# Direct rows ahead of the transformed products in a quantized residual block: the order of work on every engine, and the second weights prepared piece by piece

## The chip, the core and the metric

The kernel runs on one core of a Trainium2 chip. The metric is the device time of one execution in microseconds. All five engines of the core work: TensorE (PE in the profile), VectorE (DVE), ScalarE (ACT), GpSimd (POOL) and SyncE (SP), which here only issues DMAs.

## What is computed

A residual block on 32 images of 128 channels, 56 x 56 pixels, in float32: a 3x3 convolution with weights quantized to 3 bits, batch normalization with the statistics of the whole batch, ReLU, a second such convolution and normalization, the input added, and a ReLU.

```python
wc = clip(w / alpha_s, -4, 3); wq = round(wc) * alpha_s      # w1 and w2, 128 x 128 x 3 x 3
out = conv3x3(x, wq1)                                        # x: 32 x 128 x 56 x 56, padding 1
out = relu(batchnorm(out, gamma1, beta1))                    # mean and variance over batch, rows, columns
out = conv3x3(out, wq2)
out = relu(batchnorm(out, gamma2, beta2) + x)
```

The mean and variance need all 32 images of a convolution, so the kernel has two phases of 32 images ("steps" g = 0 to 63) with a full stop between them, and a tail that normalizes, adds the input and stores.

## The kernel before, in words

The 128 channels are the partitions. Each image is split by rows. Rows 0 to 35 go through a Winograd transform over rows in 9 tiles of 4 output rows: VectorE forms six transformed row sets (`make_qp`, `make_v`), TensorE multiplies each by three weights (`products`, six products m0 to m5 of 504 pixels each, PSUM banks 0 to 5), and VectorE combines the six results into output rows (`first_difference`, `second_difference`, `second_sum`, `rows_out`). Rows 36 to 55 are convolved directly in three chunks (`chunk`, 9 taps; chunks 0 and 2 share bank 6, chunk 1 has bank 7). Every matmul operand is split into a high part (a copy rounded to the matmul type, by ScalarE: `hi_pairs`, `hi_direct`) and a low part (the rest: VectorE's `lo_of_pair` and `lo_direct`, GpSimd's `lo_of_pairs`), and every matmul runs once for each. The planes that hold these parts are single: those of the direct rows can be written again only when the image's last chunk is done.

ScalarE also copies products out (`take_m`), copies chunks out with their sums (`take_chunk`), and squares the outputs for the variance (`square`). VectorE adds an image's sums into the totals (`add_totals`). At the end of a phase `batchnorm_affine` turns the totals into a scale and an offset; in phase 2, ScalarE applies them with a ReLU in two parts to each image before it is convolved (`relu`).

Each engine runs its own program in a fixed order, written out by hand; engines meet only through counting semaphores, and a wait holds everything behind it on its engine. In each step TensorE runs `products(g)` and then the chunks of g (`convolve`, L881). ScalarE's and VectorE's `step(g)` (L497, L707) handle image g's results and prepare image g + 1.

The weights become integers on VectorE (`clip_taps`, `round_taps`, `integer_taps`), then sums of taps (`sum_taps`, six operations), are transposed by TensorE into PSUM (21 blocks of 128 x 128) and copied out by ScalarE (`take_weights`). For the first weights this stands at the start. For the second it is interleaved in images 1 to 5, and TensorE transposes all 21 blocks between images 4 and 5 and waits until they are copied out.

SBUF holds ten images. SyncE's queue loads and spills the others in order. At the end of phase 2 it loads the residual input into buffers that lie over the planes and the first weights, each after its last reader: buffer 2 after the last low parts, 3 and 4 (the planes of the transformed rows) after the last product, 5 (the direct planes and some of the sums) after the last chunk and row, 6 over the second weights. The tail then runs image by image: VectorE scales and adds, ScalarE applies the ReLU and issues the store, and the next loads follow.

Of the kernel before, what the change touches and what calls it, by code (L numbers as in the profile page):

```python
# [20 lines left out]
SLOTS = 10  # L21
# [6 lines left out]
def residual_block(nc, x, w1, alpha1, gamma1, beta1, w2, alpha2, gamma2, beta2, out):  # L28
# [22 lines left out]
    RELU_PARTS = [(0, WINO + 1), (WINO + 1, H)]  # L51
# [7 lines left out]
    SQUARES = [(WINO, H), (0, WINO // 2), (WINO // 2, WINO)]  # L59
    NSQ = len(SQUARES)  # L60
# [16 lines left out]
    with ExitStack() as ctx:  # L77
# [16 lines left out]
        def placed(name, n, dt, start):  # L94
# [31 lines left out]
        w_int = [slots[:, SLOTS - 2, W + k * C * SUMS // 2:W + (k + 1) * C * SUMS // 2].bitcast(BF16)  # L126
                 for k in range(2)]
# [61 lines left out]

        def two_of_four(p, r0, first):  # L190
            rows = slot(p, r0, r0 + WINO).rearrange("c (r n) -> c r n", n=4 * W)
            return rows[:, :, first * W:(first + 2) * W]
# [35 lines left out]
        W_LOTS = [(0, 8), (8, 16), (16, SUMS)]  # L228
        W_BANK = [5, 0]

        def w_bank(k, h):
            return psum[:, W_BANK[k] + h, :].bitcast(BF16)

# [11 lines left out]
        def sum_taps(k, link):  # L245
# [4 lines left out]
            def stt(out, in0, scalar, in1):  # L250
                return nc.vector.scalar_tensor_tensor(out=out, in0=in0, scalar=scalar, in1=in1,
                                                      op0=ALU.mult, op1=ALU.add)
            link(stt(b, g2, 1.0, g0))
            link(stt(d, g2, 4.0, g0))
            link(stt(a, g1, 1.0, b))
            link(stt(b, g1, -1.0, b))
            link(stt(c, g1, 2.0, d))
            stt(d, g1, -2.0, d).then_inc(w_int_ready[k], 1)
# [20 lines left out]
        def _(sp):  # L279
# [8 lines left out]
            top = (WINO + 1) * W  # L288
            sp.dma_start(slot(0, 0, WINO + 1), xi[0, :, 0:top]).then_inc(x0_top_landed, 16)
            sp.dma_start(slot(0, WINO + 1, H), xi[0, :, top:PIX]).then_inc(x0_rest_landed, 16)  # L290
# [5 lines left out]
            def phase1_load(m, b, old=None, lot=None):  # L296

                sp.wait_ge(v_ready, (m - 2) * PAIRS + PAIRS)
                if isinstance(m, int) and m == SLOTS - 2:
                    sp.wait_ge(wT_ready, 2 * 6)  # L300
# [61 lines left out]
            last_step = STEPS - 1  # L362
# [7 lines left out]
            sp.wait_ge(lo_ready, last_step * LO + 1)  # L370
            sp.wait_ge(pool_lo_ready, STEPS * PLO)
            load_residual(2)

# [26 lines left out]
        def _(pool):  # L400
# [14 lines left out]
            def lo_of_pairs(g):  # L415
                for k in (1, 2):
                    pool.wait_ge(hi_ready, g * HI + (k + 1))  # L417
# [12 lines left out]
        def _(act):  # L430
# [3 lines left out]
            def take_weights(k):  # L434
                def take(first, end, h, plane, scale):
                    n = end - first
                    nc.scalar.activation(wT[k][:, first:end, :],
                                         w_bank(k, h)[:, plane * C:(plane + n) * C].rearrange("c (t o) -> c t o", o=C),
                                         ACT.Copy, scale=scale).then_inc(wT_ready, 1)

                act.wait_ge(transposed, 3 * k + 1)
                take(0, 8, 0, 0, SCALE)
                take(9, 12, 0, 0, SCALE / 4)
                act.wait_ge(transposed, 3 * k + 2)
                take(8, 9, 1, 0, SCALE)
                take(12, 18, 1, 1, -SCALE / 6)
                take(18, 19, 1, 7, SCALE / 24)
                act.wait_ge(transposed, 3 * k + 3)
                take(19, 24, 2, 0, SCALE / 24)

            def hi_pairs(g):
                for k in range(PAIRS):
# [26 lines left out]
            def square(g, p, b, phase, part):  # L479
                r0, r1 = SQUARES[part]  # L480
                if not (isinstance(g, int) and g * NSQ + part == 0):
                    act.wait_ge(squared, g * NSQ + part)
                if part == 0:
                    act.wait_ge(evac_done, g * NC + NC)
                else:
                    act.wait_ge(rows_ready, g * RR + RR)
                col = SUM_COLS + part
                nc.scalar.activation(squares[:, 0:(r1 - r0) * W], slot(p + SLOTS, r0, r1), ACT.Square,  # L488
# [8 lines left out]
            def step(g, p, b, phase, first=False, second=False, last=False, relu_next=None):  # L497
# [12 lines left out]
                if not last:  # L510
                    hi_pairs(g + 1)
                if relu_next is not None:
                    relu_next()
                for j in range(NC - 1):
                    take_chunk(g, p, b, j)

            def finish_phase(g, p, b, phase):
                take_chunk(g, p, b, NC - 1)
                for part in range(NSQ):
                    square(g, p, b, phase, part)  # L520


            take_weights(0)
            hi_pairs(0)
            act.wait_ge(x0_rest_landed, 16)
            step(0, 0, 0, 0, first=True)
            step(1, 1, 1, 0, second=True)
            for n in range(2, 5):
                step(n, n, n % 2, 0)
            take_weights(1)  # L530
            step(5, 5, 1, 0)
            with act.Fori(3, (IMAGES - 2) // 2) as i:
                for b in range(2):
                    step(i * 2 + b, i * 2 + b, b, 0)
            step(IMAGES - 2, IMAGES - 2, 0, 0)
# [390 lines left out]
```

## Time and profile before

| what | us |
|---|---|
| median of 3 runs (lowest, highest) | 1493.2 (1492.6, 1494.61) |
| profiled execution, its own time | 1492.18 |
| its span, first to last instruction | 1490.3 |
| phase 1, first product to last matmul | 24.0 to 596.8 |
| phase 2, first product to last matmul | 615.1 to 1179.4 |
| tail, to the end | 1179.4 to 1490.3 |
| TensorE, VectorE, ScalarE, GpSimd busy | 1134.6, 1128.4, 854.7, 298.5 |

Busy times are sums over the three stages, which have different limits, so they are to be read stage by stage. In a timeline, a number in brackets is the time in which the engine was idle before the instruction and what ended that; "x6" is a group of equal instructions in a row, with the time from the first start to the last end. Starts of neighbouring instructions of one engine overlap a little, so distances from start to start are the cost of one in a run. A matmul's own duration is longer than its distance to the next, since matmuls are pipelined.

### The profile page before, as it was taken

How to read it: one execution, taken by the hardware profiler on the slowest of the kernel's cores; microseconds unless marked ns; L12 is line 12 of the kernel's file. 1: busy time of each engine (PE TensorE's matmuls, PEld its weight loads, DVE VectorE, ACT ScalarE, POOL GpSimd, SP SyncE). 2: the span in 40 equal slices, each digit the busy share in tenths (PEclk: the TensorE clock that was granted, in tenths of full speed). 3: DMA queues.
4: the chain of work that ended last, by engine and by line, in shares of the span. 5: the costliest groups of instructions: out<-in, count | busy, mean ns of one | idle time of the engine just before them, and what ended most of it. 6: DMA issues, size and time to landing. Idle time of an engine off the chain costs nothing.

```text
span 1490.3 us, 18967 instructions
## 1 busy us (share of the span) xinstructions
PE 1134.6 (76%) x5802; PEld 1031.6 (69%) x5802; DVE 1128.4 (76%) x1626; ACT 854.7 (57%) x1263; POOL 298.5 (20%) x147
## 2 busy tenths in 40 slices
PE   3999999999999999599999999999999600000000
PEld 2998999999999999499999999999999600000000
DVE  7998888888888885798888888888888452322324
ACT  3555555555665554677777777777777352222234
POOL 3222222222222221322222222222222000000000
PEclk9999999999999999799999999999999855555555
DMA  4354555444442210022244555444230699999999
GB/s 164 135 197 151 193 188 195 190 172 172 172 179 108 101 43 0 1 87 87 86 172 183 194 188 195 188 172 172 86 129 33 231 414 431 430 429 429 430 430 408
DMA packets 28101, 296.88 MB, mean 199 GB/s; under 512 B 3888, under 2 KB 3888, under 8 KB 4784
## 3 DMA queue, kind: packets, MB, share of 16 engines
q1 hardware_dynamic: 22608, 245.25, 41.7%
q10 hardware_dynamic: 5472, 51.38, 8.1%
q8 instruction: 9, 0.15, 0.0%
q14 instruction: 12, 0.10, 0.0%
HBM read 174.59 MB, written 122.03 MB: 199 GB/s over the span
## 4 chain that ended last, share of the span: by engine, by line
issue 65%; DMA 17%; POOL 14%; DVE 1%; ACT 1%; POOLq 1%; ACTq 0%; DVEq 0%
POOL v_lo L418 14%; DMA slots<-conv_spill 11%; DMA out<-slots 4%; DMA xbuf<-in_x 3%; DVE slots L821 1%; ACT slots L576 1%; POOLq L423 0%; POOLq L417 0%; POOLq L77 0%; POOLq L418 0%; ACTq L580 0%; DVE tiny L748 0%; DVE affine L750 0%; DVE affine L751 0%; POOL ident L404 0%
## 5 line engine op out<-in xcount | busy, mean ns | idle before, releaser
L418 POOL TENSOR_TENSOR v_lo<-v_rows,v_hi 128x1008 fp32r<-128x1008 f32 x128 | 296.2, 2334 | 831.2 <-ACT v_hi L457 831.2
L875 PE MATMUL conv_psum<-d_hi,w1T 128*128 128x398 f32 (+2 forms) x864 | 284.6, 333 | 0.0
L875 PE MATMUL conv_psum<-d_hi,w2T 128*128 128x398 f32 (+2 forms) x864 | 284.6, 333 | 0.0
L875 PE MATMUL conv_psum<-d_lo,w1T 128*128 128x398 f32 (+2 forms) x864 | 283.3, 332 | 0.0
L875 PE MATMUL conv_psum<-d_lo,w2T 128*128 128x398 f32 (+2 forms) x864 | 283.3, 332 | 0.0
L855 PE MATMUL conv_psum<-v_hi,w2T 128*128 128x512 f32 x576 | 227.9, 396 | 18.3 <-DVE v_lo L643 18.3
L855 PE MATMUL conv_psum<-v_hi,w1T 128*128 128x512 f32 x576 | 229.2, 398 | 10.4 <-DVE v_lo L643 5.5
L488 ACT ACTIVATE squares<-slots,minus_shift 128x1008 bf16 (+3 forms) x192 | 225.0, 1172 | 8.4 <-ACT squares L488 2.9
L855 PE MATMUL conv_psum<-v_lo,w1T 128*128 128x512 f32 x576 | 229.2, 398 | 0.0
L855 PE MATMUL conv_psum<-v_lo,w2T 128*128 128x512 f32 x576 | 228.2, 396 | 0.0
L821 DVE SCALAR_TENSOR_TENSOR slots<-slots,affine,xbuf 128x3136 f32<-128x3136 f32 (+1 forms) x30 | 97.4, 3265 | 151.1 <-DMA slots<-conv_spill 146.9
L576 ACT ACTIVATE slots<-slots,affine 128x3136 f32<-128x3136 f32 (+1 forms) x34 | 93.6, 2754 | 202.8 <-DVE slots L821 202.0
L476 ACT ACTIVATE slots<-conv_psum 128x392 f32 (+3 forms) x192 | 91.5, 476 | 194.9 <-PE conv_psum L875 194.9
L457 ACT CAST v_hi<-v_rows 128x1008 fp32r<-128x1008 f32 x192 | 185.9, 1029 | 9.6 <-DVE v_rows L630 6.5
L648 DVE TENSOR_TENSOR d_lo<-slots,d_hi 128x1176 fp32r<-128x1176 f32 x64 | 88.6, 1385 | 125.1 <-ACT d_hi L462 125.1
L875 PEld LDWEIGHTS conv_psum<-d_lo,w1T 128*128 128x128 f32 x864 | 162.8, 188 | 1.3
L875 PEld LDWEIGHTS conv_psum<-d_lo,w2T 128*128 128x128 f32 x864 | 162.8, 188 | 1.3
L875 PEld LDWEIGHTS conv_psum<-d_hi,w2T 128*128 128x128 f32 x864 | 162.4, 188 | 1.4
L875 PEld LDWEIGHTS conv_psum<-d_hi,w1T 128*128 128x128 f32 x864 | 162.4, 188 | 1.3
L462 ACT CAST d_hi<-slots 128x1176 fp32r (+1 forms) x64 | 75.5, 1180 | 131.4 <-PE conv_psum L875 131.4
L606 DVE SCALAR_TENSOR_TENSOR q_rows<-slots 128x2016 f32 (+1 forms) x64 | 144.2, 2253 | 4.2 <-ACT slots L494 4.2
L855 PEld LDWEIGHTS conv_psum<-v_hi,w2T 128*128 128x128 f32 x576 | 109.1, 189 | 42.2 <-DVE v_lo L643 18.5
(75 smaller groups left out, 1509.0 us busy)
## 6 DMA issues: line engine op xcount, KB each, us to landing
conv_spill<-slots SPq DMA_DIRECT2D x44, 1568.0 KB, 6.1
slots<-conv_spill SPq DMA_DIRECT2D x44, 1568.0 KB, 10.9
slots<-in_x SPq DMA_DIRECT2D x31, 1568.0 KB, 8.9
out<-slots ACTq DMA_DIRECT2D x30, 1568.0 KB, 11.5
xbuf<-in_x SPq DMA_DIRECT2D x28, 1568.0 KB, 52.1
xbuf_w<-in_x SPq DMA_DIRECT2D x4, 1568.0 KB, 51.9
out<-slots ACTq DMA_DIRECT2D x4, 784.0 KB, 10.8
slots<-in_L_conv_w SPq DMA_DIRECT2D x2, 576.0 KB, 9.8
```

The costliest lines, as they stand in the source:

```text
L418: nc.gpsimd.tensor_tensor(pair_window(1, k), pair_rows(k), pair_window(0, k).bitcast(F32), ALU.subtract).then_inc(pool_lo_ready, 1)
L457: nc.scalar.copy(pair_window(0, k), pair_rows(k)).then_inc(hi_ready, 1)
L462: nc.scalar.copy(window(d_plane[0], 0, D_ROWS), rows_of(slot(p + SLOTS, WINO - 1))).then_inc(hi_ready, 1)
L476: nc.scalar.activation(rows_of(slot(p + SLOTS, r0, r1)), bank_rows(CHUNK_BANK[j], r1 - r0), ACT.Identity, accum_out=sums[b][:, col:col + 1 ...
L488: nc.scalar.activation(squares[:, 0:(r1 - r0) * W], slot(p + SLOTS, r0, r1), ACT.Square, bias=minus_shift[:, phase:phase + 1], accum_out=s ...
L576: nc.scalar.activation(z, z, ACT.Relu, bias=affine[:, 1, 1:2]).then_inc(final_ready, 1)
L606: return nc.vector.scalar_tensor_tensor(out=out, in0=in0, scalar=scalar, in1=in1, op0=ALU.mult, op1=ALU.add)
L648: nc.vector.tensor_tensor(window(d_plane[1], 0, D_ROWS), rows_of(slot(p, WINO - 1)), window(d_plane[0], 0, D_ROWS).bitcast(F32), ALU.subtr ...
L821: nc.vector.scalar_tensor_tensor(out=z, in0=z, scalar=affine[:, 1, 0:1], in1=xbuf[b][:, r0 * W:r1 * W], op0=ALU.mult, op1=ALU.add).then_in ...
L855: last = nc.tensor.matmul(bank_run(M_BANK[k], TILES), w[:, M_WEIGHT[k] + kw, :], run(v_plane[half], k * TILES, (k + 1) * TILES, kw - 1), s ...
L875: last = nc.tensor.matmul(bank_run(CHUNK_BANK[j], r1 - r0), w[:, kh * 3 + kw, :], run(d_plane[half], r0 - WINO + 1, r1 - WINO + 1, kw - 1) ...
```

## The change

On all engines the direct rows of an image now come before its transformed rows. TensorE runs the chunks of g and then `products(g)`. ScalarE copies the high part of the direct rows of g + 1 at the head of `step(g)`, and copies out chunks 0 and 1 of g + 1 at its end; VectorE makes the low part of the direct rows of g + 1 ahead of `make_v(g + 1)`. The ReLU parts and the two loads of the first image are swapped and cut at row 35. For the first image TensorE transposes nine blocks as soon as the integer taps exist, starts on the direct rows, and transposes the other twelve after the first chunk. `add_totals` stands ahead of the low part; the last two output rows change places, and the squares of the transformed rows follow in two parts as their rows are ready. VectorE's work on the second weights is spread over images 0 to 8, one operation to an image; TensorE transposes them in three lots between the chunks and the products of images 10, 11 and 12, all into bank 7, and ScalarE copies a lot out in the same step. The integers of the second weights lie in the end of the second weights' own arena. At the end of phase 2, the load of buffer 5 is issued ahead of those of 3 and 4.

```diff
-    RELU_PARTS = [(0, WINO + 1), (WINO + 1, H)]
+    RELU_PARTS = [(WINO - 1, H), (0, WINO - 1)]
...
-        W_LOTS = [(0, 8), (8, 16), (16, SUMS)]
-        W_BANK = [5, 0]
+        W_LOTS = [[(0, 8), (8, 9), (9, 17), (17, SUMS)], [(0, 8), (8, 16), (16, SUMS)]]
+        W_BANK = [[0, 1, 2, 3], [7, 7, 7]]
+        W2_FIRST = 10
+        EXPLICIT = 14
+        TAKES = 6
...
             load_residual(2)
+
+            sp.wait_ge(chunk_done, STEPS * NC)
+            sp.wait_ge(sums_ready, STEPS * SR)
+            load_residual(5)
 
             sp.wait_ge(m_done, STEPS * M)
             load_residual(3)
             load_residual(4)
-
-            sp.wait_ge(chunk_done, STEPS * NC)
-            sp.wait_ge(rows_ready, STEPS * RR)
-            load_residual(5)
...
+            def take_w2(h):
+                act.wait_ge(transposed, len(W_LOTS[0]) + h + 1)
+                if h == 0:
+                    take(1, 0, 0, 8, 0, SCALE)
+                    take(1, 0, 9, 12, 0, SCALE / 4)
+                if h == 1:
+                    take(1, 1, 8, 9, 0, SCALE)
+                    take(1, 1, 12, 18, 1, -SCALE / 6)
+                    take(1, 1, 18, 19, 7, SCALE / 24)
+                if h == 2:
+                    take(1, 2, 19, 24, 0, SCALE / 24)
...
+                elif part == 1:
+                    act.wait_ge(rows_ready, g * RR + 2)
+                    y, n = two_of_four(p + SLOTS, 0, 1), 2 * N
...
+                else:
                     act.wait_ge(rows_ready, g * RR + RR)
+                    y, n = outer_two(p + SLOTS), 2 * N
...
-                hi_direct(g, p)
-                if not first:
-                    take_chunk(g - 1, p + (SLOTS - 1), 1 - b, NC - 1)
+                if not last:
+                    input_ready()
+                    hi_direct(g + 1, p + 1)
+                take_chunk(g, p, b, NC - 1)
                 take_m(g, 0)
...
                 if not last:
                     hi_pairs(g + 1)
+                if w2_lot is not None:
+                    take_w2(w2_lot)
                 if relu_next is not None:
                     relu_next()
-                for j in range(NC - 1):
-                    take_chunk(g, p, b, j)
+                if not last:
+
+                    if not first:
+                        act.wait_ge(totalled, g)
+                    for j in range(NC - 1):
+                        take_chunk(g + 1, p + 1, 1 - b, j)
...
+            act.wait_ge(x0_rest_landed, 16)
+            hi_direct(0, 0)
+            take_w1()
             hi_pairs(0)
-            act.wait_ge(x0_rest_landed, 16)
-            step(0, 0, 0, 0, first=True)
+            for j in range(NC - 1):
+                take_chunk(0, 0, 0, j)
+            phase1(0, 0, 0, first=True)
...
             act.wait_ge(affine_ready, 1)
             relu(0, 0)
+            act.wait_ge(relu_ready, 1)
+            hi_direct(IMAGES, SPILL)
             relu(0, 1)
-            hi_pairs(IMAGES)
             relu(1, 0)
             relu(1, 1)
+            hi_pairs(IMAGES, (0,))
+            take_chunk(IMAGES, SPILL, 0, 0)
+            hi_pairs(IMAGES, (1, 2))
+            take_chunk(IMAGES, SPILL, 0, 1)
...
-                dve.wait_ge(m_done, g * M + M)
-                dve.wait_ge(sums_ready, g * SR + 5)
-                row(3, m5, 1.0, d)
+                dve.wait_ge(m_done, g * M + 5)
                 dve.wait_ge(sums_ready, g * SR + 6)
                 row(0, m0, 1.0, s)
+                dve.wait_ge(m_done, g * M + M)
+                row(3, m5, 1.0, d)
...
                     make_qp(g + 1, p + 1)
-                lo_direct(g, p)
-                if input_ready is not None:
+                    lo_direct(g + 1, p + 1)
                     make_v(g + 1)
                 first_difference(g)
                 second_difference(g)
+                if not first:
+                    add_totals(g - 1, 1 - b, phase)
                 if input_ready is not None:
                     lo_of_pair(g + 1, 0)
                 second_sum(g)
                 rows_out(g, p, b)
                 if first:
                     find_shift(g, phase)
-                else:
-                    add_totals(g - 1, 1 - b, phase)
...
-            def convolve(g, w):
-                products(g, w)
+            def convolve(g, w, after_chunk=None):
                 for j in range(NC):
                     chunk(g, j, w)
+                    if after_chunk is not None:
+                        after_chunk(j)
+                products(g, w)
...
+            def lot_of_w2(n):
+                def transposes(j):
+                    if j == NC - 1:
+                        pe.wait_ge(w_int_ready[1], 2)
+                        pe.wait_ge(evac_done, n * NC + 2)
+                        transpose_lot(1, n - W2_FIRST)
+                return transposes
...
+            convolve(0, wT[0], rest_of_w1)
+            for n in range(1, EXPLICIT):
+                if n in range(W2_FIRST + 1, W2_FIRST + 4):
+
+                    pe.wait_ge(wT_ready, TAKES + (2, 5, TAKES)[n - 1 - W2_FIRST])
+                convolve(n, wT[0], lot_of_w2(n) if n in range(W2_FIRST, W2_FIRST + 3) else None)
```

## Rows read from the trace of the kernel before

**Rows 1.** Windows: stretch, length, busy of each engine, PE clock, DMA share, GB/s.

```profile
200.00:300.00 100.00, 100.00 (x518) 91.65 (x517) 87.07 (x138) 56.70 (x101) 26.46 (x12) 1.00 0.51 193
...
1200.00:1300.00 100.00, 0.00 (x0) 0.00 (x0) 33.25 (x11) 29.83 (x11) 0.00 (x0) 0.50 1.01 429
```

**Rows 2.** Waits, whole span: engine, line, releaser: total us, times, longest.

```profile
PE conv_psum L855 <- DVE v_lo L643: 23.8, 2, 18.3
```

**Rows 3.** Timeline of PE, 15 to 49 us: start, us, instruction.

```profile
16.13 2.40 PE L832 MATMUL conv_psum<-ident,slots 128*128 128x128 bf16 x21 [16.13 <-DVE slots L251]
24.03 0.77 PE L855 MATMUL conv_psum<-v_hi,w1T 128*128 128x512 f32 x1 [5.50 <-DVE v_lo L643]
...
28.86 0.41 PE L855 MATMUL conv_psum<-v_lo,w1T 128*128 128x512 f32 x1
31.72 0.50 PE L855 MATMUL conv_psum<-v_hi,w1T 128*128 128x512 f32 x1 [2.45 <-POOL v_lo L418]
...
35.67 0.42 PE L855 MATMUL conv_psum<-v_hi,w1T 128*128 128x512 f32 x1
...
48.17 0.39 PE L855 MATMUL conv_psum<-v_hi,w1T 128*128 128x512 f32 x1
```

**Rows 4.** Timeline of DVE, 9 to 30 us.

```profile
9.69 2.74 DVE L241 TENSOR_SCALAR slots<-slots 128x1152 bf16<-128x1152 f32 x1
12.46 3.52 DVE L251 SCALAR_TENSOR_TENSOR slots<-slots 128x384 bf16<-128x384 bf16 x6
...
22.68 1.20 DVE L643 TENSOR_TENSOR v_lo<-v_rows,v_hi 128x1008 fp32r<-128x1008 f32 x1
...
28.97 0.68 DVE L630 TENSOR_TENSOR v_rows<-q_rows 128x504 f32<-128x504 f32 x1
```

**Rows 5.** ACT's timeline at the start; POOL's L418, min/median/max ns; the L462 group.

```profile
17.17 3.04 ACT L437 ACTIVATE w1T<-conv_psum 128x1024 fp32r<-128x1024 bf16 x6 [13.25 <-PE conv_psum L832]
...
L418 POOL TENSOR_TENSOR v_lo<-v_rows,v_hi x6: 2133/2242/8870, 22.8 to 59.7; 128x1008 fp32r<-128x1008 f32 x6
...
L462 ACT CAST d_hi<-slots 128x1176 fp32r x52 | 61.4, 1180 | 112.6 <-PE conv_psum L875 112.6
```

**Rows 6.** Timelines of ACT and PE around the second weights, 100 to 123 us.

```profile
108.16 2.89 ACT L457 CAST v_hi<-v_rows 128x1008 fp32r<-128x1008 f32 x3
...
100.87 0.39 PE L855 MATMUL conv_psum<-v_hi,w1T 128*128 128x512 f32 x1
...
109.21 0.35 PE L875 MATMUL conv_psum<-d_hi,w1T 128*128 128x398 f32 x1
...
118.44 1.35 PE L832 MATMUL conv_psum<-ident,slots 128*128 128x128 bf16 x21
122.20 0.50 PE L855 MATMUL conv_psum<-v_hi,w1T 128*128 128x512 f32 x1 [2.41 <-ACT w2T L437]
```

**Rows 7.** Timelines of PE, DVE and ACT between the phases, 585 to 616 us.

```profile
596.47 0.29 PE L875 MATMUL conv_psum<-d_lo,w1T 128*128 128x284 f32 x1
615.07 0.79 PE L855 MATMUL conv_psum<-v_hi,w2T 128*128 128x512 f32 x1 [18.30 <-DVE v_lo L643]
...
585.59 0.69 DVE L671 TENSOR_TENSOR conv_psum<-m,conv_psum 128x504 f32<-128x504 f32 x1
...
589.18 0.68 DVE L678 SCALAR_TENSOR_TENSOR slots<-conv_psum,s 128x504 f32<-128x504 f32 x1
...
601.31 0.17 DVE L697 TENSOR_TENSOR totals<-totals,sums 128x10 f32<-128x10 f32 x1 [11.37 <-ACT squares L488]
...
604.88 3.28 ACT L494 ACTIVATE slots<-slots,affine 128x2072 f32<-128x2072 f32 x2 [3.60 <-DVE affine L751]
```

**Rows 8.** Timeline of DVE in the stream of images.

```profile
299.65 1.39 DVE L648 TENSOR_TENSOR d_lo<-slots,d_hi 128x1176 fp32r<-128x1176 f32 x1 [2.00 <-ACT d_hi L462]
```

**Rows 9.** Timeline of SP and a window where the tail begins (columns as in rows 1).

```profile
1170.23 0.80 SPq L356 DMA_DIRECT2D xbuf<-in_x  x2
...
1179.00:1193.00 14.00, 0.42 (x4) 0.18 (x2) 8.16 (x16) 6.21 (x9) 0.55 (x1) 0.63 0.72 262
```

More of the change, by code:

```diff
@@ L188, in every_fourth, with outer_two @@
             return slot(p, 0, WINO).rearrange("c (r four w) -> c r four w", four=4, w=W)[:, :, r0, :]
+        def outer_two(p):
+            rows = slot(p, 0, WINO).rearrange("c (r four w) -> c r four w", four=4, w=W)
+            return rows[:, :, 0:4:3, :]
         def two_of_four(p, r0, first):
@@ L451, in hi_pairs, with take, take_w1 @@
-            def hi_pairs(g):
-                for k in range(PAIRS):
+            def take(k, h, first, end, plane, scale):
+                n = end - first
+                nc.scalar.activation(wT[k][:, first:end, :],
+                                     w_bank(k, h)[:, plane * C:(plane + n) * C].rearrange("c (t o) -> c t o", o=C),
+                                     ACT.Copy, scale=scale).then_inc(wT_ready, 1)
+            def take_w1():
+                act.wait_ge(transposed, 1)
+                take(0, 0, 0, 8, 0, SCALE)
+                act.wait_ge(transposed, 2)
+                take(0, 1, 8, 9, 0, SCALE)
+                take(0, 0, 9, 12, 0, SCALE / 4)
+                act.wait_ge(transposed, 3)
+                take(0, 2, 12, 18, 0, -SCALE / 6)
+                take(0, 2, 18, 20, 6, SCALE / 24)
+                act.wait_ge(transposed, 4)
+                take(0, 3, 20, 24, 0, SCALE / 24)
@@ new lines, in take_w2, with hi_pairs @@
+            def take_w2(h):
[9 more added lines that the diff above has]
+                    take(1, 2, 19, 24, 0, SCALE / 24)
+            def hi_pairs(g, pairs=range(PAIRS)):
+                for k in pairs:
@@ L495, in relu, with step @@
                                      scale=affine[:, 0, 0:1]).then_inc(relu_ready, 1)
-            def step(g, p, b, phase, first=False, second=False, last=False, relu_next=None):
-                hi_direct(g, p)
-                if not first:
-                    take_chunk(g - 1, p + (SLOTS - 1), 1 - b, NC - 1)
+            def step(g, p, b, phase, first=False, second=False, last=False, input_ready=None, relu_next=None,
+                     w2_lot=None):
+                if not last:
+                    input_ready()
+                    hi_direct(g + 1, p + 1)
+                take_chunk(g, p, b, NC - 1)
                 take_m(g, 0)
@@ L545, in relu_next, with relu_over @@
                         relu(m + 2, part)
-                act.wait_ge(relu_ready, m * NR + NR)
-                step(m + IMAGES, m + SPILL, b, 1, first, second, last,
+                def relu_over():
+                    act.wait_ge(relu_ready, m * NR + 2 * NR)
+                step(m + IMAGES, m + SPILL, b, 1, first, second, last, relu_over,
                      None if isinstance(m, int) and m >= IMAGES - 2 else relu_next)
@@ L767, in _ @@
             link(round_taps(0))
-            link(integer_taps(0))
-            sum_taps(0, link)
+            integer_taps(0).then_inc(w_int_ready[0], 1)
+            lo_direct(0, 0)
+            dve.wait_ge(w_int_ready[0], 1)
+            for n in range(SUM_OPS - 1):
+                link(sum_taps(0, n))
+            sum_taps(0, SUM_OPS - 1).then_inc(w_int_ready[0], 1)
             dve.wait_ge(zeros_ready, 2)
@@ L773, in _ @@
             phase1(0, 0, 0, first=True)
-            phase1(1, 1, 0)
             dve.wait_ge(w_landed[1], 16)
             link(clip_taps(1))
+            phase1(1, 1, 0)
             link(round_taps(1))
             phase1(2, 0, 1)
-            link(integer_taps(1))
-            phase1(3, 1, 1)
-            sum_taps(1, link)
-            phase1(4, 0, 2)
-            phase1(5, 1, 2)
-            with dve.Fori(3, (IMAGES - 2) // 2) as i:
+            integer_taps(1).then_inc(w_int_ready[1], 1)
+            dve.wait_ge(w_int_ready[1], 1)
+            for n in range(3, EXPLICIT):
+                phase1(n, n % 2, n // 2)
+                if n - 3 < SUM_OPS - 1:
+                    link(sum_taps(1, n - 3))
+                if n - 3 == SUM_OPS - 1:
+                    sum_taps(1, n - 3).then_inc(w_int_ready[1], 1)
+            with dve.Fori(EXPLICIT // 2, (IMAGES - 2) // 2) as i:
                 for b in range(2):
@@ L827, in _, with transpose_lot @@
         def _(pe):
-            def transpose_weights(k):
-                pe.wait_ge(w_int_ready[k], 1)
-                for h, (first, end) in enumerate(W_LOTS):
-                    for t in range(first, end):
-                        last = nc.tensor.transpose(w_bank(k, h)[:, (t - first) * C:(t - first + 1) * C],
-                                                   w_int[k][:, t * C:(t + 1) * C], ident[:, :])
-                    last.then_inc(transposed, 1)
+            def transpose_lot(k, h):
+                first, end = W_LOTS[k][h]
+                for t in range(first, end):
+                    last = nc.tensor.transpose(w_bank(k, h)[:, (t - first) * C:(t - first + 1) * C],
+                                               w_int[k][:, t * C:(t + 1) * C], ident[:, :])
+                last.then_inc(transposed, 1)
             def products(g, w):
```

117 lines of the change are left out of this document (51 added, 66 removed).

## The prediction

> **What bounds the kernel now.** I read the busy table by stage first [rows 1]. Between 200 and 300 us TensorE is busy for all 100 us at full clock and VectorE for 87; between 1200 and 1300 us TensorE does nothing and the DMA engines are full at 429 GB/s. So two phases are bound by TensorE and the tail by DMA. Then I read TensorE's waits [rows 2] and found each in the timeline: 16.13 and 5.50 us before the first product and 2.45 us for GpSimd inside the first image [rows 3], 2.41 us around the second weights [rows 6], 18.30 us between the phases [rows 7]. Everywhere else matmul follows matmul. One image is 36 products in 8.34 us (100.87 to 109.21) and 54 direct matmuls in 9.23 us (to 118.44), 17.57 us together [rows 6], 64 times. An edit inside this stream is free unless it makes TensorE wait; what can be won or lost lies at the edges. The profiled execution took 1492.18 us, 1.9 us more than its span, and the median shown is 1.0 us above it.
>
> **The stream of images.** Before and after, the copy of the next direct rows starts when an image's direct matmuls end, that is when its products start; only the label of the image differs. Counted from the start of the products, ScalarE's and VectorE's work keeps its place, and VectorE keeps the 2.00 us in which it waits for that copy in each image [rows 8]. I price this reordering at nothing, under cover of those 2.00 us; were they used up, each 0.05 us more per image would cost 62 x 0.05 = 3.1 us. The totals, moved ahead of the low part, find the squares done: ScalarE ends them 7.3 us after the products' start (108.16 less 100.87, where the high copies follow them) and VectorE gets there at about 7.9. The second weights' operations, 0.6 us for a sum and 2.74 for the largest [rows 4], come one to an image against 2.00 us of slack; the excess of 0.74 is made good in the next image.
>
> **The start: 10.6 us won.** VectorE has the integer taps at 12.43 (9.69 and 2.74) [rows 4]. TensorE transposes nine of them at once instead of 21 after the sums, from 12.6. In the row of before the first copy-out starts 1.04 us after the first transpose [rows 3, 5]; the first two copies are some 1.3 of the 3.04 us for all six, so the direct matmuls start at 14.9, where the products started at 24.03 [rows 3]. Their low part (1.39 us) [rows 8] ends at 13.9, in time. At first TensorE runs at 1.2 GHz: a product every 0.43 us from 24.03 to 28.86, against 0.23 later [rows 3]. I take 4 us of that, which lose 4 x (1 - 0.23/0.43) = 1.8 us. The first chunk (18 matmuls, 3.3 us and the 1.8) ends at 20.0, the other 12 transposes at 20.8, the second chunk at 24.05. The third uses the first one's bank and waits for ScalarE's copy, which now stands behind the three high copies, and these wait for VectorE: sums delayed by 1.3 to 17.3, then 6.8 us for the transformed rows (15.90, the end of the sums, to 22.68) [rows 4] is 24.1; the last high copy and the chunk's copy add 1.65: 25.75. A pause of 1.7 us. Third chunk 2.7 and products 8.34 end at 36.8; before, image 1 started at 48.17 [rows 3]: 11.4 us won. A pause can drop the clock: the one of 2.45 us before 31.72 was followed by 1.2 GHz until 35.67 (that is 3.4 us, 1.5 us lost) [rows 3], the one of 2.41 before 122.20 by none [rows 6]. For this shorter one I take half of 1.5, between bounds of 0 and 1.5.
>
> GpSimd's first v_lo took 8.87 us where the least is 2.13 [rows 5]; if that is its own first-time cost, it ends at 24.1 + 8.9 = 33.0, when the third product, due at 31.2, has waited 1.8 us. I take nothing for it: 22.79 + 8.87 - 2.13 is 29.5, the moment when VectorE's unbroken run of operations from 22.68 ended (28.97 and 0.68) [rows 4], so it looks like waiting for VectorE; in the new order VectorE pauses near 28.6 for the direct rows, and GpSimd is done by 30.8. The Trainium skill has the reason ("SBUF — State Buffer", section "Who interferes with whom"): a VectorE instruction with two SBUF inputs and a GpSimd one that reads SBUF exclude each other, and the second to issue waits for the whole first. By that rule this term is 0 and the sum stays; by a first-time cost the sum is 1.8 us more, or 3.3 with the clock.
>
> **The second weights: 11.1 us lost.** Before, 21 transposes and a wait stood between 118.44 and 122.20, 3.8 us and 0.1 for the restart [rows 6]. After, the transposes (1.35 us together, the same row) are split over images 10, 11 and 12, between chunks and products. But TensorE waits for the copies of each lot before the next image's first chunk, and ScalarE takes a lot only after the high copies. Those end 10.18 us after the products' start (108.16 + 2.89 - 100.87) [rows 6], the products themselves after 8.34. The copies of a lot take 1.4, 1.2 and 0.75 us (parts of the 3.04 [rows 5]), so TensorE pauses 3.2, 3.0 and 2.5 us: 8.7. With 1.35 and three restarts of 0.1 it is 10.4 us against 3.9, 6.5 lost. Each pause is longer than the one of 2.45 us that dropped the clock, so I take 1.5 us behind each, 4.6 in all; bounds 0 and 7 (two low stretches behind some).
>
> **Between the phases: 6.1 us won.** The last image now ends with products. VectorE's chain of last sums and rows takes 4.27 us (585.59 to 589.18 and 0.68) [rows 7]. It is held until the previous image's squares are done, because the totals now stand ahead of it: 7.45 us after the products' start, so it ends at 11.7, 3.2 after TensorE. One square is left (1.25 us), then totals and affine, 3.57 us (601.31 to 604.88) [rows 7]: 8.1. The first ReLU is now 21 rows, 1.35 us of the 3.28 for 56 [rows 7], the high copy 1.18 [rows 5], the low part 1.39 [rows 8], the semaphores 0.2: 12.2 us. Before it was 18.3 (596.47 and 0.29 to 615.07) [rows 7]. Without the wait on the totals it would be 7.1; if a chunk's copy, which stands behind 3.28 us of ReLUs a second time, came 1.6 late, 4.5.
>
> **The tail: 5.9 us lost.** Two residual loads were issued when the last products ended, at 1170.23, with 9.23 us of direct matmuls still to come [rows 9]; two more followed at TensorE's end, 1179.45. After, the products are last, and SP's load of the sixth buffer, which waits for all six sums, stands ahead of the two: all four go out 2.1 us after TensorE's end. The issue moves 11.3 us closer to the end. From the first output on the DMA engines are full [rows 1], so what they could not do earlier comes at the end. Of the 11.3 us some were gaps: from 1179 to 1193 the engines moved 262 GB/s in place of 429 [rows 1, 9], 14 x (1 - 262/429) = 5.4 us lost. The four loads (6.4 MB, 15 us at 429 GB/s) now fill these; 5.9 remain, for the first output is stored some 14.6 us after TensorE's end and no later gap is left to take them. Bounds 5 (six sums not held by the totals, 1 us earlier) and 8 (gaps half filled).
>
> **Sum.** -10.6 + 6.5 + 4.6 - 6.1 + 5.9 = +0.3 us: 1492.5 against this execution's 1492.18, 1493.5 against the median.
>
> **Rivals.** (1) *Slower*: GpSimd's first operation is slow by itself. Place: the third product of image 0; price 1.8 and the 1.5 of the clock, 1496.8; it decides once the first v_lo ends later than 31.2 us. For it: only the first of all was that slow [rows 5]; against it: the coincidence at 29.5. (2) *Slower*: VectorE's 2.00 us are used up and it sets the pace; at 0.08 us an image 1498.5. For it: VectorE is at 87 of 100; against: its order from the products' start is the old one. (3) *Faster*: the pauses for the weights leave the clock alone: -4.6, 1488.9. For it: the wait before 122.20; against: these pauses are longer. (4) *Faster*: the tail is not moved, because the four loads fit under the end of the phase: 1493.5 - 5.9 = 1487.6. Against it: full DMA engines to the end. (5) The second weights are hidden, as the change says: no pause, no clock, only 1.65 us of transposes and restarts in place of 3.9: 1493.5 - 11.1 - 2.2 = 1480.2. Against it: 10.18 stands against 8.34, both from rows.
>
> **How the numbers follow.** Forecast 0.47, its own range 1490 to 1497; rivals 0.18, 0.10, 0.14, 0.07 and 0.04. About 0.2% (3.0 us: below 1490.2 or above 1496.2) is what a measurement of this kernel tells from no change. Faster: rivals 4 and 5 whole, 0.09 of rival 3 and 0.02 of the forecast: 0.22. Slower: 0.10 of rival 1, 0.09 of rival 2 and 0.05 of the forecast: 0.24. Same: 0.54. The range 1487.3 to 1499.0 leaves out rival 5, some of rivals 2 and 4 and little else.
>
> **What would show it.** Right: the first direct matmul near 14.9 and image 1 near 37 to 38.5; three TensorE waits on w2T of 2.5 to 3.2 us, each followed by matmuls at half pace; TensorE idle 12 us between the phases; two to four residual loads issued 2 us after the last product, and a span that ends some 316.8 us after TensorE does (before: 310.9). Wrong: no waits on w2T; a wait on v_lo of GpSimd in image 0; VectorE without its 2 us in the stream; a tail as long as before.

## The result and the profile after

The changed kernel took 1490.3 us (median of 20 executions, 1489.0 to 1494.4) against 1492.5 for the kernel before, measured beside it (20 executions). The ratio is 0.9984, interval 0.9977 to 0.9990; a second measurement gave 0.9984, interval 0.9975 to 0.9992 (1490.0, 11 executions). So the change won 0.16%, some 2.3 us, where the forecast was 0.3 us lost. The time lies in the range, and the gain is smaller than the 0.2% that I had named as what a measurement can tell, but the interval leaves out no change: the forecast missed the sign.

Two profiles of the changed kernel exist. The first took 1491.95 us, more than the median; the second (from the experiment below) 1489.2. Set against the profile of before, stage by stage, in us:

| stage | before | forecast | first profile | second profile |
|---|---|---|---|---|
| start, to the first matmul of image 1 | 48.2 | -10.6 | -11.7 | -11.4 |
| rest of phase 1 | 548.6 | +11.1 | +10.8 | +8.0 |
| TensorE idle between the phases | 18.3 | -6.1 | -5.9 | -5.9 |
| phase 2 | 564.3 | 0 | +0.4 | +0.4 |
| tail, from the last product | 310.9 | +5.9 | +6.1 | +6.0 |
| span | 1490.3 | +0.3 | -0.3 | -2.9 |

Four of the five stages agree with each other and with the forecast within 1.1 us. One differs by 2.8 us between two executions of one program: the rest of phase 1, where the second weights are prepared.

TensorE's timeline of the first profile has the places where it stood still (start, length, instruction, and in brackets the idle time and what ended it); it answers to [rows 3, 6, 7]. The first direct matmul comes at 14.76, image 1 at 36.44 instead of 48.17, and three waits for copies of the second weights stand ahead of images 11, 12 and 13.

```profile
14.76 0.70 PE L925 MATMUL conv_psum<-d_hi,w1T 128*128 128x398 f32 x1 [1.17 <-ACT w1T L440]
...
25.34 0.42 PE L925 MATMUL conv_psum<-d_hi,w1T 128*128 128x342 f32 x1 [1.72 <-ACT slots L493]
...
36.44 0.35 PE L925 MATMUL conv_psum<-d_hi,w1T 128*128 128x398 f32 x1
...
215.81 0.70 PE L925 MATMUL conv_psum<-d_hi,w1T 128*128 128x398 f32 x1 [3.02 <-ACT w2T L440]
...
238.40 0.45 PE L925 MATMUL conv_psum<-d_hi,w1T 128*128 128x398 f32 x1 [2.76 <-ACT w2T L440]
...
260.45 0.70 PE L925 MATMUL conv_psum<-d_hi,w1T 128*128 128x398 f32 x1 [2.32 <-ACT w2T L440]
...
608.24 0.70 PE L925 MATMUL conv_psum<-d_hi,w2T 128*128 128x398 f32 x1 [12.42 <-DVE d_lo L691]
```

ScalarE's rows ahead of the first of these three waits: it makes the high copies, and takes the lot of weights only then.

```profile
211.58 2.88 ACT L474 CAST v_hi<-v_rows 128x1008 fp32r<-128x1008 f32 x3
214.37 1.39 ACT L440 ACTIVATE w2T<-conv_psum 128x1024 fp32r<-128x1024 bf16 x2
```

The waits of the first profile sum it up (total, times, longest); they answer to [rows 2]:

```profile
DVE d_lo L691 <- ACT d_hi L479: 110.3, 52, 6.4
...
PE conv_psum L925 <- DVE d_lo L691: 12.4, 1, 12.4
...
PE conv_psum L925 <- ACT w2T L440: 8.1, 3, 3.0
```

Windows of the first profile behind the three waits (columns as in [rows 1]; the number after POOL's is TensorE's granted clock). Each wait is followed by 3.0 to 3.4 us at 0.50, the level of 1.2 GHz; behind the second one, 1.2 us at full clock come first.

```profile
215.80:219.00 3.20, 3.19 (x10) 3.18 (x11) 3.10 (x9) 0.00 (x0) 2.60 (x2) 0.50 1.01 310
...
238.40:239.60 1.20, 1.20 (x7) 1.20 (x8) 1.20 (x4) 0.00 (x0) 1.20 (x2) 0.99 1.04 293
239.60:242.90 3.30, 3.30 (x11) 3.29 (x11) 3.20 (x6) 0.00 (x0) 1.23 (x1) 0.50 0.96 357
...
260.40:263.40 3.00, 2.95 (x9) 2.94 (x10) 2.90 (x7) 0.00 (x0) 2.91 (x2) 0.50 0.97 297
```

The same places in the second profile: the waits are equally long (3.02, 2.76 and 2.32 us), but only the first is followed by half pace. That is the 2.6 to 2.8 us between the two profiles, 1.3 to 1.4 us for a fall.

```profile
216.10:218.00 1.90, 1.87 (x8) 1.86 (x9) 1.80 (x5) 0.00 (x0) 1.90 (x2) 0.72 1.08 291
218.00:220.40 2.40, 2.40 (x9) 2.39 (x8) 2.40 (x5) 0.00 (x0) 0.72 (x1) 0.51 0.98 413
...
238.70:242.00 3.30, 3.22 (x18) 3.22 (x19) 3.19 (x9) 0.03 (x1) 2.52 (x2) 1.00 0.94 300
...
259.20:262.50 3.30, 3.20 (x17) 3.20 (x18) 3.20 (x11) 0.05 (x1) 2.98 (x2) 1.00 0.97 304
```

In the tail, SyncE's queue issues three residual loads (buffers 5, 3 and 4) in a row, 2.1 to 3.0 us after TensorE's end at 1172.97, and the one over the second weights 3.6 us after it (first profile; answers to [rows 9]). In the 4 us behind that end the DMA engines move 53 GB/s; from 1199 on they are full, as before.

```profile
1175.11 1.28 SPq L361 DMA_DIRECT2D xbuf<-in_x  x3
1176.56 0.85 SPq L361 DMA_DIRECT2D xbuf_w<-in_x  x1
...
1173.00:1177.00 4.00, 0.00 (x0) 0.00 (x0) 3.33 (x10) 1.91 (x5) 0.00 (x0) 1.00 0.29 53
...
1199.00:1480.00 281.00, 0.00 (x0) 0.00 (x0) 93.57 (x29) 80.95 (x30) 0.00 (x0) 0.50 1.01 430
```

### The profile page after: what moved, and what is told of

It reads as the page before. It is cut to its first block, busy times and chain, and to the rows that moved or that the text cites. A ratio compares the mean times of both kernels' runs of the same rounds, so it can differ in the third digit from the quotient of the medians.

```text
span 1490.0 us, 18697 instructions
## 1 busy us (share of the span) xinstructions
PE 1136.8 (76%) x5802; PEld 1033.1 (69%) x5802; DVE 1141.8 (77%) x1626; ACT 855.4 (57%) x1263; POOL 306.3 (21%) x147
## 4 chain that ended last, share of the span: by engine, by line
issue 64%; DMA 18%; POOL 14%; DVE 1%; ACT 1%; POOLq 1%; ACTq 0%; DVEq 0%
POOL v_lo L422 14%; DMA slots<-conv_spill 10%; DMA out<-slots 4%; DMA xbuf<-in_x 3%; DVE slots L872 1%; ACT slots L619 1%; POOLq L427 0%; POOLq L421 0%; POOLq L77 0%; POOLq L422 0%; ACTq L623 0%; DVE affine L793 0%; DVE tiny L790 0%; DVE affine L792 0%; POOL ident L408 0%
## 5 line engine op out<-in xcount | busy, mean ns | idle before, releaser
L422 POOL TENSOR_TENSOR v_lo<-v_rows,v_hi 128x1008 fp32r<-128x1008 f32 x128 | 304.0, 2395 | 835.1 <-ACT v_hi L474 835.1
L925 PE MATMUL conv_psum<-d_hi,w1T 128*128 128x398 f32 (+2 forms) x864 | 289.0, 338 | 11.0 <-ACT w2T L440 8.1
L925 PE MATMUL conv_psum<-d_lo,w1T 128*128 128x398 f32 (+2 forms) x864 | 286.6, 336 | 0.0
L691 DVE TENSOR_TENSOR d_lo<-slots,d_hi 128x1176 fp32r<-128x1176 f32 x64 | 90.7, 1416 | 110.3 <-ACT d_hi L479 110.3
L905 PEld LDWEIGHTS conv_psum<-v_lo,w1T 128*128 128x128 f32 x576 | 108.7, 189 | 24.1
## 6 DMA issues: line engine op xcount, KB each, us to landing
slots<-conv_spill SPq DMA_DIRECT2D x44, 1568.0 KB, 10.8
out<-slots ACTq DMA_DIRECT2D x30, 1568.0 KB, 11.7
```

The source lines that it names most:

```text
L422: nc.gpsimd.tensor_tensor(pair_window(1, k), pair_rows(k), pair_window(0, k).bitcast(F32), ALU.subtract).then_inc(pool_lo_ready, 1)
L691: nc.vector.tensor_tensor(window(d_plane[1], 0, D_ROWS), rows_of(slot(p, WINO - 1)), window(d_plane[0], 0, D_ROWS).bitcast(F32), ALU.subtr ...
L905: last = nc.tensor.matmul(bank_run(M_BANK[k], TILES), w[:, M_WEIGHT[k] + kw, :], run(v_plane[half], k * TILES, (k + 1) * TILES, kw - 1), s ...
L925: last = nc.tensor.matmul(bank_run(CHUNK_BANK[j], r1 - r0), w[:, kh * 3 + kw, :], run(d_plane[half], r0 - WINO + 1, r1 - WINO + 1, kw - 1) ...
```

## Experiments

**The changed kernel again.** No edit.

> The changed kernel unchanged, for a second profile and more times. Theory A (the number of clock falls behind the three pauses differs from run to run): the median stays near 1490.3 us, the times again spread over 4 to 5 us, and a profile with a time below 1491 shows fewer than three pauses followed by matmuls at half pace, 1.5 us less for each. Theory B (three falls in every run, the gain against the forecast lies elsewhere): three half-pace stretches in this profile as well, and any time difference between the two profiles lies at the start, between the phases or in the tail.

Measured 1490.0 us, 1489.2 to 1492.6; its profile (1489.2) is the second one above, with one fall. Two edits further on, of the load of buffer 5 and of the totals, leave the weights as they are, so their profiles count too: one fall behind the first wait in the one, one behind the second in the other (windows of both, in this order). Over four profiles the wait of 3.02 us was followed by half pace in three, that of 2.76 in two, that of 2.32 in one: six of twelve. Theory A holds in this; three falls each time do not.

```profile
217.80:221.10 3.30, 3.30 (x12) 3.28 (x11) 3.20 (x6) 0.00 (x0) 1.32 (x1) 0.50 0.95 365
```

```profile
238.90:242.20 3.30, 3.30 (x12) 3.27 (x11) 3.20 (x6) 0.00 (x0) 1.44 (x1) 0.50 0.94 354
```

**The wait behind chunk 0.** Chunk 0 of the next image writes bank 6, and the transposes wrote bank 7, which chunk 1 is the first to need again. So TensorE can run chunk 0 before it waits.

```diff
-                    pe.wait_ge(wT_ready, TAKES + (2, 5, TAKES)[n - 1 - W2_FIRST])   # ahead of image n
...
+                    if j == 0 and n > W2_FIRST:                                     # behind its chunk 0
+                        pe.wait_ge(wT_ready, TAKES + (2, 5, TAKES)[n - 1 - W2_FIRST])
```

> TensorE waits for the copies of a lot of second weights only behind chunk 0 of the next image (3.3 us later), ahead of chunk 1, which is the first user of their bank. The three waits (3.0, 2.8, 2.3 us: 8.1 in all) should vanish. If a pause also costs the clock, 1.5 us more for each fall: theory A (two falls in the median run) 1490.3 - 8.1 - 3.0 = 1479.2; theory B (three in each) 1490.3 - 12.6 = 1477.7; rival 3 of the prediction (no fall costs anything) 1482.2. If the falls make the spread of the times, it shrinks from 5 us to about 2.

Measured 1479.0 us (1478.7 to 1479.5; ratio to before 0.9909, interval 0.9894 to 0.9923): 11.0 less than the changed kernel, of which 8.1 is standing. The spread shrank to 0.8 us. The granted clock is 1.00 from the first image's second chunk to the gap between the phases, and from 3.3 us behind the gap to the last product. The profile's list of TensorE's waits is without w2T:

```profile
PE conv_psum L882 <- DVE slots L251: 12.6, 1, 12.6
PE conv_psum L925 <- DVE d_lo L691: 12.4, 1, 12.4
PE conv_psum L925 <- ACT slots L493: 1.6, 1, 1.6
PE conv_psum L925 <- ACT w1T L440: 1.2, 1, 1.2
PE conv_psum L905 <- POOL v_lo L422: 0.2, 1, 0.2
```

**The stops filled with work.** The waits stay; twelve matmuls for nothing run in most of each. This tells the clock from the standing.

```diff
+                    pe.wait_ge(lo_ready, n * LO + 1)
+                    pe.wait_ge(evac_done, n * NC)
+                    for _ in range(12):
+                        nc.tensor.matmul(bank_run(CHUNK_BANK[0], 7), wT[0][:, 4, :], run(d_plane[0], 1, 8, 0),
+                                         start=True, stop=True)
                     pe.wait_ge(wT_ready, TAKES + (2, 5, TAKES)[n - 1 - W2_FIRST])
```

> The changed kernel, with its three waits for the second weights where they are, but TensorE fills most of each with twelve extra matmuls of 398 columns into the bank that the next chunk clears (2.2 us of the 3.0, 2.8 and 2.3). Their results are thrown away. The standing of 8.1 us stays, only the clock can change. Theory A (what the late wait won beyond 8.1 us were falls of the clock, about two in the median run): no half pace behind the three places, 1479.0 + 8.1 = 1487.1, 3.0 below the changed kernel, and a smaller spread. Rival (the falls cost the median run nothing, and the late wait won 3 us elsewhere): 1490.1, no change.

Measured 1487.9 us (1487.5 to 1488.9): 2.1 less than the changed kernel in its second measurement (2.4 less than in the first), with a spread of 1.4 us. What is left of the first stop is 0.84 us, and the next 18 matmuls run at full clock; so do those behind the other two.

```profile
213.03 2.35 PE L966 MATMUL conv_psum<-d_hi,w1T 128*128 128x398 f32 x12
216.21 0.45 PE L925 MATMUL conv_psum<-d_hi,w1T 128*128 128x398 f32 x1 [0.84 <-ACT w2T L440]
...
216.20:219.50 3.30, 3.29 (x18) 3.29 (x19) 3.20 (x9) 0.00 (x0) 2.62 (x2) 1.00 1.01 331
```

So the falls cost the median execution 2.1 us. From the start of image 10 to that of image 14 TensorE took 80.6 us in this kernel, without a fall; 82.1 in each of the three profiles with one; and 84.9 in the profile with three. A fall costs 1.4 to 1.5 us by that, and the median holds between one and two. Of the 11.0 us that the late wait won, 8.1 is standing and 2.1 clock. The remaining 0.8 is what a restart costs even at full clock: in the series of short stops below, an image took 19.54 us from start to start (97.91 to 117.45), 0.27 more than its 17.57 and the stop of 1.70, and three times 0.27 is 0.8.

**Stops of three lengths.** To the kernel with the late wait, a wait of TensorE ahead of images 3 to 12 is added, on a sum or an output row of the image before.

```diff
+                if 3 <= n <= 12:
+                    pe.wait_ge(sums_ready, (n - 1) * SR + 4)      # short
...
+                    pe.wait_ge(rows_ready, (n - 1) * RR + 2)      # middle
...
+                    pe.wait_ge(rows_ready, (n - 1) * RR + RR)     # long
```

> The kernel of e2_late_wait (1479.0 us, no waits for the weights) with a stop of TensorE put ahead of images 3 to 12, ten in all, each until the fourth sum of the image before, about 1.6 us after its last product. Theory A (whether a fall comes depends on more than the length; the shorter the stop, the rarer): 10 x 1.6 and few or no falls, 1495 us, up to 1498 with two. Rival (the length alone decides, with an edge between the stop of 1.7 us at the start, that no fall followed, and 3.0): none of the ten is followed by half pace, 1495.

> The same with ten stops of about 2.9 us (until the second output row of the image before), the length of the pauses in the changed kernel. Theory A: about half of the ten are followed by a stretch at half pace of 3.3 us that loses 1.6: 1479.0 + 29 + 8 = 1516, with both kinds in one profile. Rival (length alone): all alike, none (1508) or all ten (1524).

> The same with ten stops of about 5.4 us (until the last output row of the image before). Theory A: nearly every stop is followed by half pace, 9 or 10 of ten, with 1.6 us lost for each: 1479.0 + 54 + 16 = 1549. Rival (falls are not made by stops of some us at all; only the 12 us between the phases do it): no half pace, 1533.

Measured 1503.3, 1531.6 and 1560.6 us. In each series the first stop, behind image 2, is 3.1 us longer than the nine others. Stops of 1.70 us: none of the nine was followed by half pace, the first (4.77 us) was. Stops of 2.90 us: all nine were, and so was the first, of 5.97. Stops of 5.48 us: all nine were, and so was the first, of 8.55. Beyond the standing (20.1, 32.0 and 57.9 us in all) the ten stops cost 4.2, 20.6 and 23.7 us, 0.4, 2.1 and 2.4 each. Two stops of the short series, then one of the middle one (timeline and window of each):

```profile
97.91 0.45 PE L925 MATMUL conv_psum<-d_hi,w1T 128*128 128x398 f32 x1 [1.70 <-DVE conv_psum L714]
...
117.45 0.45 PE L925 MATMUL conv_psum<-d_hi,w1T 128*128 128x398 f32 x1 [1.70 <-DVE conv_psum L714]
...
97.90:102.00 4.10, 4.09 (x22) 4.09 (x23) 4.00 (x11) 0.44 (x2) 3.51 (x2) 1.00 0.98 327
```

```profile
124.09 0.70 PE L925 MATMUL conv_psum<-d_hi,w1T 128*128 128x398 f32 x1 [2.90 <-DVE slots L721]
...
124.00:128.00 4.00, 3.91 (x14) 3.90 (x15) 3.86 (x10) 0.00 (x0) 2.37 (x2) 0.62 0.91 336
```

My theory A expected half of the middle stops to be followed by a fall and was wrong there: all of them were. But length alone doesn't decide either, since the wait of 3.02 us in the changed kernel was followed by full clock in one profile of four, and that of 2.76 in two. What decides between two equal stops stays open. The Trainium skill ("TensorE: Matmul & The Clock Gate", "Part 1: The HAM clock gate") says that the gate judges TensorE's activity on a schedule that runs by itself and doesn't begin with the kernel; the unequal fate of equal waits agrees with that, and no run here shows the schedule itself.

**The load of buffer 5.** Only four of the six sums touch its columns.

```diff
-            sp.wait_ge(sums_ready, STEPS * SR)
+            sp.wait_ge(sums_ready, STEPS * SR - 2)
```

> The load of buffer 5 waits for four sums of the last image instead of six (the two others touch no column of that buffer), so the loads of buffers 5, 3, 4 and 6 leave at the end of the last product instead of 2.1 us behind it. Theory (the tail is as long as the loads are late): 2.1 us won, 1488.2. Rival (the loads fit into gaps of the DMA engines either way, and the tail starts with the affine): 0, 1490.3.

Measured 1487.3 us (1486.8 to 1491.6; 0.9971, interval 0.9960 to 0.9981): 2.7 won, where the theory had 2.1 and the rival nothing. The tail went from 316.9 (second profile) to 314.1. In the 4 us in which the loads start, the DMA engines moved 182 GB/s in the second profile of the changed kernel and 358 in this one:

```profile
1172.00:1176.00 4.00, 0.00 (x0) 0.00 (x0) 2.44 (x9) 1.93 (x4) 0.00 (x0) 0.58 0.61 182
```

```profile
1172.00:1176.00 4.00, 0.00 (x0) 0.00 (x0) 2.51 (x8) 2.33 (x4) 0.00 (x0) 0.69 0.90 358
```

**The totals behind the rows, in the last image of a phase.**

```diff
-                if not first:
+                if not first and input_ready is not None:
                     add_totals(g - 1, 1 - b, phase)
...
                 rows_out(g, p, b)
+                if not first and input_ready is None:
+                    add_totals(g - 1, 1 - b, phase)
```

> In the last image of each phase alone, the totals of the image before stand behind the output rows again, so VectorE's last sums don't wait for the squares. Theory (the wait holds the chain of the last sums): the gap between the phases shrinks from 12.4 to 11.4 us, and the tail by 1.0 us because the six sums and the affine come earlier: 2.0 in all, 1488.3. Rival (the squares or the last product set the end of the chain anyway): 0, 1490.3.

Measured 1488.7 us (1487.7 to 1490.4; 0.9974, interval 0.9964 to 0.9985): 1.3 won, where the theory had 2.0. In the profile the gap is 0.95 shorter and the tail 0.8 (316.1):

```profile
605.47 0.70 PE L927 MATMUL conv_psum<-d_hi,w2T 128*128 128x398 f32 x1 [11.47 <-DVE d_lo L691]
```

**The three edits together**, and then **buffer 5 in two parts**:

> The three edits of e2_late_wait, e3_load5 and e4_totals_last together. If they add up (11.1, 2.8 and 1.4 us): 1474.8. If the tail's share of e4_totals_last is already contained in e3_load5, since both let the four loads leave earlier: 1479.0 - 2.8 - 0.9 = 1475.3.

```diff
+            split = 2 * ((D_PLANE + 7) // 8 * 8)
+            sp.dma_start(xbuf[5][:, 0:split], xi[FINAL[5][1]][:, 0:split]).then_inc(res5_first, 16)
             sp.wait_ge(sums_ready, STEPS * SR - 2)
-            load_residual(5)
+            sp.dma_start(xbuf[5][:, split:PIX], xi[FINAL[5][1]][:, split:PIX]).then_inc(res_landed[5], 16)
```

> The kernel of e8_three with the load of buffer 5 in two parts: the columns that lie over the direct planes (2400 of 3136) leave as soon as the last chunk of the last image is done, 8.3 us before the last product; the rest as in e8_three. Theory (the DMA engines stand still there, and what they move then is missing at the end): 1.2 MB at 429 GB/s, 2.9 us won, 1471.6. Rival (the tail starts with the affine and not with the loads): 0, 1474.5.

Measured 1474.5 us (1474.2 to 1474.6) for the three: they add up (1474.8 was expected for that). With the split 1473.3 (1472.7 to 1474.1; ratio to before 0.9872, interval 0.9857 to 0.9887), the best kernel of the study, 16.7 us below the changed one. The split won 1.2 instead of 2.9 us; the tail is 311.6 instead of 313.4, 1.8 shorter and nearly the 310.9 of before. The early part does move where the engines had been still (19 and 237 GB/s in one window of the two kernels); image 1 started 0.56 us later in the second of these profiles (37.07 against 36.51), behind a longer stretch at half pace at the start, which explains why the time fell by less than the tail. Where the rest of the 2.9 us went stays open.

```profile
1152.00:1154.00 2.00, 2.00 (x10) 1.63 (x9) 0.53 (x1) 1.80 (x3) 0.00 (x0) 1.00 0.05 19
```

```profile
1152.00:1154.00 2.00, 2.00 (x10) 1.60 (x9) 0.00 (x0) 1.37 (x2) 0.00 (x0) 1.00 0.72 237
```

**The gap between the phases filled**, one edit, measured twice:

```diff
+            pe.wait_ge(evac_done, IMAGES * NC)
+            for _ in range(150):
+                nc.tensor.transpose(w_bank(1, 0)[:, 0:C], ident[:, :], ident[:, :])
             convolve(IMAGES, wT[1])
```

> The kernel of e9_split, with 150 transposes of the identity by TensorE in the gap between the phases (some 9.6 us of its 11.5), results thrown away. Theory (a stop that is filled with work leaves the clock at 2.4 GHz): no half pace behind the gap, 1.0 to 2.0 us less than e9_split. Rival (the pace after the gap is low for another reason, such as the first use of the second weights): no change.

> The kernel of e11_busy_gap unchanged, for a second profile: its profiled execution took 1473.1 us, its other three 1477.6 to 1480.4. If the profile is one of the slow kind, theory A says that stretches at half pace stand somewhere in the phases that the first profile lacks, 1.6 us lost for each of 3.3 us; rival: the extra time lies in the gap itself or in the tail.

Measured 1478.0 us (1473.1 to 1480.4, four executions), then 1473.5 (1472.5 to 1474.4, two): no gain. The transposes took 8.55 us and left a wait of 3.09; the matmuls restarted at full clock, and 1.5 us later the clock fell all the same, so the theory was wrong here. Both profiles are of executions near 1473, so where the longer ones lost their time stays open.

```profile
582.84 8.55 PE L977 MATMUL conv_psum<-ident 128*128 128x128 bf16 x150
594.48 0.45 PE L932 MATMUL conv_psum<-d_hi,w2T 128*128 128x398 f32 x1 [3.09 <-DVE d_lo L694]
...
596.00:598.00 2.00, 2.00 (x8) 1.99 (x7) 2.00 (x2) 2.00 (x2) 0.00 (x0) 0.51 0.00 0
```

## Why the prediction was wrong, step by step

**The step that failed** is the clock behind the weights: "Each pause is longer than the one of 2.45 us that dropped the clock, so I take 1.5 us behind each, 4.6 in all". It was drawn from one wait that was followed by a fall and one of 2.41 us that was not [rows 3, 6], so the rows themselves held both kinds, and I made a rule of the difference of 0.04 us. The third pause, forecast at 2.5 us, even came out at 2.32, shorter than both. What failed is that a fall comes behind each; the cost of one, 1.5, was about right (1.4 to 1.5). Measured: 2.1 us in the median execution. A first profile with three falls would have confirmed the wrong term; only more profiles of the same kernel, and the filled stops, showed the mixture. Rival 3 (the pauses leave the clock alone) was nearer in size but is false as well: six of twelve waits were followed by half pace. What makes a fall come behind one wait and not behind its equal stays open.

**Half a fall at the start**, +0.75, was not there: the pause of 1.72 us (1.41 in the second profile) was followed by full clock. The chunk start at 14.9 and the pause of 1.7 at the third chunk came out (14.76 and 1.72). The 11.4 us won, before that half fall, came out at 11.7, 11.4, 11.0 and 10.8 in the four profiles: the first stretch at half pace was of nine matmuls in the first of them and of sixteen in the last, so that what it costs, set at 1.8 us, differs from execution to execution too.

**From forecast to measurement.** 1493.5 less 2.5 (4.6 - 2.1) and 0.75 is 1490.2; before's median is 0.7 lower than the three times shown, and phase 2 (+0.4), the tail (+0.1 or 0.2) and the gap (+0.2) give 0.7 to 0.8 back: 1490.3, against 1490.3 and 1490.0 measured. That it closes to a tenth is partly luck, as single terms differ by more than that between profiles. The kernel before spreads over 3.1 us as well; only one profile of it exists, and whether its own waits [rows 3, 6] make that spread is not shown.

**The pauses and the rest of the weights**, 3.2, 3.0 and 2.5 us: 3.02, 2.76 and 2.32, for the reason given, copies behind the high copies (211.58 and 214.37 above; the last copy ends at 215.76, and TensorE starts at 215.81). The three pauses are 0.6 us shorter in all than forecast; the three restarts, 0.1 us each in the forecast, cost 0.27 each, which makes up for 0.5 of that.

**Between the phases**, 12.2 us: 12.42. That the totals hold the last sums is shown by the edit that moves them (11.47). In the trace it is this wait of VectorE, in the first profile:

```profile
594.73 0.17 DVE L740 TENSOR_TENSOR totals<-totals,sums 128x10 f32<-128x10 f32 x1 [0.90 <-ACT squares L512]
```

**The tail**, 5.9 us lost: 6.1 and 6.0. The mechanism, late loads, is shown by the two edits that move loads alone: both make the tail shorter, by 2.8 and 1.8 us. The exchange is not one for one (2.8 for loads some 2.4 us earlier, 1.8 for 2.9 us of transfers), so that 5.9 came out this closely is partly luck. The edit of the totals lets the loads and the affine come earlier at once and can't tell them apart. Rival 4 is false. **The stream**: in phase 1, an image without a wait takes TensorE 17.57 us, as before, and VectorE still waits for the direct high copies, 110.3 us in 52 waits (97.1 in 52, 1.9 each, in the kernel with the late wait). So rival 2 is false.

**GpSimd's first low part** (rival 1) made TensorE wait for nothing in image 0. The rule drawn from the Trainium skill ("SBUF — State Buffer", "Who interferes with whom") agrees with the rows of the first profile. GpSimd's first operation starts at 23.76 and takes 6.44 us, to 30.20. VectorE's unbroken run ends at 28.14 (26.93 and 1.21), 2.06 us earlier, and the least that this operation takes is 2.13 [rows 5]. GpSimd's second operation ends at 33.45, and VectorE's sum that was issued at 31.36 takes 2.63 in place of 0.67 us, to 33.99.

```profile
L422 POOL TENSOR_TENSOR v_lo<-v_rows,v_hi x1: 6437/6437/6437, 23.8 to 23.8; 128x1008 fp32r<-128x1008 f32 x1
...
23.76 9.69 POOL L422 TENSOR_TENSOR v_lo<-v_rows,v_hi 128x1008 fp32r<-128x1008 f32 x2 [21.77 <-ACT v_hi L474]
...
26.93 1.21 DVE L666 TENSOR_TENSOR p_rows<-slots 128x1008 f32<-128x1008 f32 x1
29.56 1.88 DVE L691 TENSOR_TENSOR d_lo<-slots,d_hi 128x1176 fp32r<-128x1176 f32 x1 [1.43 <-ACT d_hi L479]
31.36 2.63 DVE L672 TENSOR_TENSOR v_rows<-q_rows 128x504 f32<-128x504 f32 x1
```

## What to carry to other kernels

Price a stop of TensorE of two to three microseconds as its standing, its restart (0.27 us here) and a part of a fall, between none and the whole, when the profile holds both kinds, and look at several profiles before you read one as the kernel. A wait that guards a bank belongs ahead of the first matmul that writes this bank, not ahead of the image: here that alone was worth 11 us, nearly five times the whole change. When a phase ends in a stage bound by DMA, issue each load behind the last reader of its own columns, and split it where the readers end at different times.

## What the runs showed of the hardware

At the start, nine matmuls of 398 columns took 2.84 us, the pace that goes with 0.50 elsewhere (ten in 3.20), while the window's clock column reads 1.00 (first profile). The trace's clock records begin only at 17.70 us, where the pace changes to the full one; ahead of them 1.00 is no measurement. So at the start the pace has to be read from the distances of the matmuls.

```profile
14.76:17.60 2.84, 2.84 (x9) 2.83 (x10) 2.74 (x5) 0.34 (x1) 0.00 (x0) 1.00 1.04 436
```

A fall can come after the restart: 1.2 us behind the second wait of the first profile, 1.5 us behind the filled gap.
